# Idle matmuls on TensorE in the waits of a two-layer perceiver kernel

**Profile.** How to read it: one execution, slowest core, us unless ns; L and a number is a source line. 1 busy time by engine, 2 the same in 40 slices (tenths; PEclk the granted TensorE clock), 3 DMA queues, 4 the chain that set the end, 5 groups by cost and what they waited for, 6 DMA issues and landing times.

```text
span 555.6 us, 8928 instructions
## 1 busy us (share of the span) xinstructions
PE 461.4 (83%) x2945; PEld 346.3 (62%) x2945; DVE 414.9 (75%) x1020; ACT 299.3 (54%) x565; POOL 99.7 (18%) x104
## 2 busy tenths in 40 slices
PE   5784479999999999547685979999885579999996
PEld 2342356777877777333343968888774447777774
DVE  3479867677777775767888796778767658888886
ACT  4244134566777665333233567765652227777774
POOL 1011002112221120170000121332200022222220
PEclk9978566999999999775898899999996659999999
DMA  8951000111101100000010000000001010111101
GB/s 312 408 233 57 0 1 1 57 57 58 58 4 53 57 15 2 0 1 1 1 38 1 3 1 2 2 1 2 1 2 40 0 38 1 65 48 38 38 2 38
DMA packets 7569, 24.11 MB, mean 43 GB/s; under 512 B 790, under 2 KB 3014, under 8 KB 7404
## 3 DMA queue, kind: packets, MB, share of 16 engines
q1 hardware_dynamic: 7532, 23.63, 11.6%
HBM read 23.11 MB, written 0.52 MB: 43 GB/s over the span
## 4 chain that ended last, share of the span: by engine, by line
PE 58%; DVE 21%; issue 8%; ACT 7%; DMA 3%; SPq 2%; POOL 1%; DVEq 0%; ACTq 0%; POOLq 0%
PE pair L338 13%; PE pair L339 13%; PE pair L340 13%; DMA arena<-in_zT 3%; PE turn L332 2%; DVE arena L1625 2%; PE pair L722 1%; PE turn L507 1%; DVE Y L1271 1%; DVE work L1447 1%; PE turn L338 1%; PE pair L648 1%; DVE st L1248 1%; PE pair L700 1%; ACT YT L846 1%
## 5 line engine op out<-in xcount | busy, mean ns | idle before, releaser
L338 PE MATMUL pair<-yTh,wh 128*128 128x512 f32 x134 | 65.5, 489 | 3.3 <-ACT work L932 3.3
L1733 DVE TENSOR_TENSOR pair<-work,turn 128x512 f32<-128x512 f32 x64 | 44.4, 696 | 18.0 <-ACT work L1097 16.3
L1097 ACT ACTIVATE work<-pair,vec 128x512 f32<-128x512 f32 x64 | 44.1, 689 | 25.5 <-PE pair L340 19.8
L339 PE MATMUL pair<-yTl,wh 128*128 128x512 f32 x134 | 55.7, 415 | 0.0
L340 PE MATMUL pair<-yTh,wl 128*128 128x512 f32 x134 | 55.3, 412 | 0.0
L1481 DVE TENSOR_TENSOR pair<-work,pair 128x512 f32<-128x512 f32 x48 | 33.3, 694 | 25.3 <-PE pair L340 22.1
L1152 POOL TENSOR_TENSOR wl<-wraw,wh 128x512 fp32r<-128x512 f32 x24 | 31.1, 1301 | 116.5 <-ACT wh L868 116.5
L932 ACT ACTIVATE work<-pair 128x512 f32<-128x512 f32 x64 | 38.3, 598 | 17.5 <-PE pair L340 16.6
L956 ACT ACTIVATE ph<-pair 128x512 fp32r<-128x512 f32 x48 | 28.7, 599 | 23.3 <-DVE pair L1481 23.1
L338 PE MATMUL pair<-ph,wh 128*128 128x512 f32 x96 | 39.1, 407 | 2.4 <-DVE pl L1501 2.3
L340 PE MATMUL pair<-ph,wl 128*128 128x512 f32 x96 | 38.4, 400 | 0.0
(11 more groups left out here) (295 smaller groups left out, 1168.4 us busy)
## 6 DMA issues: line engine op xcount, KB each, us to landing
wraw<-in_w SPq DMA_DIRECT2D x8, 768.0 KB, 4.3
arena<-in_zT SPq DMA_DIRECT2D x8, 514.0 KB, 10.8
arena<-in_z SPq DMA_DIRECT2D x8, 512.0 KB, 11.5
wraw<-in_w SPq DMA_DIRECT2D x7, 512.0 KB, 3.3
mat<-in_mat SPq DMA_DIRECT2D x1, 2312.0 KB, 18.6
row<-in_row SPq DMA_DIRECT2D x1, 576.0 KB, 18.0
X<-in_x SPq DMA_DIRECT2D x1, 512.0 KB, 4.1
arena<-in_w SPq DMA_DIRECT2D x1, 512.0 KB, 3.9
```

The source lines that it names most:

```text
L338: pe.matmul(out, ah, bh, start=start, stop=False)
L339: pe.matmul(out, ah, bl, start=False, stop=False)
L1097: act.activation(act_out[q % 2], UP1[q % 4], ACT.Relu, bias=vec[:, bass.ds(at, 1)])\
L1733: dve.tensor_tensor(UP1[q % 4], act_out[q % 2], bank[h], ALU.mult).then_inc(m["mul"], 1)
```

**Starting point.**

- median of 3 runs: 557.21 us
- lowest and highest: 554.51 and 557.38 us
- the profiled execution: 557.42 us
- its span, first to last instruction: 555.6 us
- TensorE busy: 461.4 us (83%), 2945 matmuls
- VectorE busy: 414.9 us (75%)
- ScalarE busy: 299.3 us (54%)
- GpSimd busy: 99.7 us (18%)
- mean granted clock of TensorE: 0.889

**Reference program.**

```
x = x + xattn_mlp(ln(x), ctx)        # cross attention with gelu
x = x + rwkv(ln(x))                  # time mix, a scan over the 32 tokens
x = x + moe0(ln(x))                  # 1 shared + 7 routed experts, top 2, SwiGLU, width 512
x = x + decoder(ln(x), ctx)          # causal self attention, cross attention, feed-forward,
                                     # each with its residual and layer norm
x = x + helical_attn(ln(x))          # 16 heads
x = x + moe1(ln(x))                  # 16 experts, top 3, relu, width 256
```

**Patch.** A helper `idle(n, b)` issues `n` matmuls of zeros: the zero weights `zerob` against the first 512 columns of `g3b`, into PSUM bank `b`, which at that place no engine reads before something else overwrites it. Each is complete in itself (`start` and `stop`), waits for nothing and signals nothing. They stand in TensorE's program ahead of instructions that wait: 168 of them in 21 bursts. One wait is added, `r_er` ahead of router 0, so that bank 7 has been read by ACT before the first burst writes it. No other instruction is added, removed or moved on any engine.

```diff
+            def idle(n, b):
+                for k in range(n):
+                    pe.matmul(bank[b], zerob[:, :], g3b[:, 0:HN], start=True, stop=True)
...
                 def first_gates():
                     shared_value(3)
                     for q in range(3):
+                        if q:
+                            idle(2, 7)
                         gate(0, q)
+                    idle(8, 7)
...
                 for h in range(2):
                     pe.matmul(acc[h], zerob[:, :], g3b[:, h * HN:(h + 1) * HN], start=True, stop=False)
+                idle(28, 5)
                 turn_gates(3 * NE1, 1)
...
             pe.wait_ge(const_ready, 1)
+            pe.wait_ge(r_er, 2)
             first_values, first_gates, main = moe0()
             for h in range(2):
+                if h == 1:
+                    idle(7, 7)
                 pe.wait_ge(r_rw, h + 1)
                 for i in range(HT):
                     last = pe.matmul(blk(MIXED_OUT[h], i), blk(rw(h), i), mcol("Wo"), start=True, stop=True)
                 last.then_inc(r_out, 1)
                 if h == 1:
                     first_values()
+                idle((19, 8)[h], 7)
                 n = turn4(lambda i: Y[:, h * HT + i, :])
+                idle(2, 7)
                 pe.wait_ge(feat_ready, n)
                 logits("router", NE0 - 1, 0, range(h * HT, (h + 1) * HT))
...
             for h in range(2):
+                idle((7, 5)[h], 5)
                 n = turn4(lambda i: Y[:, h * HT + i, :])
+                idle(2, 5)
                 pe.wait_ge(feat_ready, n)
...
             for h in range(2):
+                idle((3, 8)[h], 5)
                 n = turn4(lambda i: blk(sprob(h), i))
+                idle(2, 5)
                 pe.wait_ge(feat_ready, n)
...
                 if t == NT:
+                    idle(16, 2)
                     turn_half(0)
 
-            pe.wait_ge(feat_ready, turn_half(0))
+            idle(18, 5)
+            n = turn_half(0)
+            idle(2, 5)
+            pe.wait_ge(feat_ready, n)
             cross(1, other_turns)
...
+            idle(7, 5)
             turn_results(1)
+            idle(2, 5)
             project_out(1)
             for h in range(2):
                 if h == 1:
                     pe.wait_ge(h_x, 2)
+                    idle(10, 5)
                 n = turn4(lambda i: Y[:, h * HT + i, :])
+                idle(2, 5)
                 pe.wait_ge(feat_ready, n)
                 logits("gate", NE1, 1, range(h * HT, (h + 1) * HT))
             moe1()
```

**Forecast.** Between the full-clock expert loops, TensorE and VectorE work in turns, so low-clock products that VectorE waits for count in full. Gains of 3.4 + 2.3 + 1.6 + 3.05 = 10.35 from 557.42 gave 547.0 us, range 541.5 to 553.

**After the run.** The edit saved 1.5% of the run time.

The changed kernel takes **549.22 us** (median of 5 runs, 543.52 to 551.86) where the kernel before, run beside it, takes 556.27 (554.51 to 557.38): a ratio of 0.985, with a 95% interval of 0.981 to 0.988. (One of the five, 551.86, counts as a slow run; the ratio is of the fast runs and so is not the quotient of the two medians, 0.987.) The forecast was 547.0 with a range of 541.5 to 553. The profiled execution of after is its fastest, 543.52 us with a span of 541.7; the other four had mean granted clocks of 0.952 to 0.960, this one 0.972.

What follows compares the result with a forecast made beforehand.

Steps and rivals of the forecast that it cites:

- Zeros and the clock: Zero matmuls raise the clock: router 0's 19 start cold and it comes up part of the way through; 4.4 to 8.2 us.
- The slower rival: All bursts: zeros don't lift the clock, each idle matmul costs 0.43 us and TensorE comes late; 578 us, chance 0.11.
- Router 0, 3.4 us: Router 0: second `Wo` product gives 0.92, VectorE's wait for logits 0.58, first expert matmuls 1.95; sum 3.4 us.
- Self attention, 1.35 us: Decoder's self attention: the second half's faster transposes and scores count, the first half's are hidden; 1.35 us.
- Into the cross attention, 0.95: Cross attention's start: VectorE's wait of 0.65 us goes, and 0.3 comes off its later wait of 1.29.
- Feed-forward, 1.6: Feed-forward's start: 16 idle matmuls hold the clock through the norm; faster first products and last weighted sum give 1.6 us.
- Router 1, 2.05 ahead of the gates: Router 1 before its gates: net 1.0 us from transposes and L772, then 1.05 from second-half transposes and VectorE's logits wait.
- Behind them, 1.0: Gates, biases and first experts after router 1: clock falls again behind the 28; 1.0 us taken from 0 to 4.7.
- The sum: Whole kernel: router 0, self and cross attention, feed-forward and router 1 save 3.4 + 2.3 + 1.6 + 3.05 = 10.35 us.
- Held throughout: Rival: the gap behind the 28 doesn't drop the clock and the cross attention keeps it; 543 us, chance 0.25.
- Half held: Rival: clock also falls in small gaps bursts leave; mainly the product right behind each burst gains; 552.5 us, chance 0.15.
- Hidden: Rival: TensorE's gain ends as longer waits, since VectorE sets the pace; 556 us, chance 0.04.

Runs made afterwards that it cites:

- the second profile: The changed kernel run once more, unaltered, and profiled again: 548.23 us, ratio 0.989.

**Where the prediction was right and where wrong.**

The direction and the range were right; the forecast of 547.0 was 2.2 us short of the median. By its own steps:

**Zeros and the clock.** Right. The burst of 19 starts at 0.50 and the clock is at 1.00 from 58 us, 4 us into it; the following 14 us are at full clock with idle rows between the turns. The slower rival is gone. The three kernels with one part each show the same: with router 0's bursts 0.97 from 58 to 72 us, without them 0.51 and 0.50. The Trainium skill, page "TensorE: Matmul & The Clock Gate", Part 1, has the clock gate follow how busy the array has been, and speaks of zero operands only for its limiter by peak current. The trace agrees with the first; on the second no run here says anything.

**Router 0, 3.4 us.** Right in mechanism. Second `Wo` product and VectorE's wait were to give 1.50: the row from the second `Wo` product to the gates fell by 1.58 in both profiles, and no wait is left ahead of VectorE's first step (L1368 at 73.62 in after follows its predecessor directly). The experts' first matmuls were to give 1.95; that row fell by 2.23 and 2.16. What the sum left out is that the burst of 7 can itself run at the low clock, the overrun that the prediction named as a sign of error: 0.6 us in one profile of two. In the profiles it did so behind the longer waits that the burst of 19 left (1.21 us and more). The prediction had 6.54 us free and a burst of 4.4 to 8.2, and counted only what comes late, not what ends early.

**Self attention, 1.35 us.** This step failed: 22.05 became 22.13 and 21.85. The step that was wrong is that the second half's products count in full up to the next norm's result. They counted up to its first step (1.27 and 1.54 us sooner, 1.35 forecast), and GpSimd took 1.34 back. The prediction asked what TensorE's faster products meet next, and looked at VectorE's norm without asking why two of its steps of 128x4 took 0.60 and 1.00 us when others take 0.16. It was there to be read in the trace of before: two neighbouring rows, one on VectorE and one on GpSimd, that end together.

**Into the cross attention, 0.95.** 1.11 and 1.02. The wait of 0.65 has gone; that of 1.29 is still 1.08, and 0.62 in the second profile.

**Feed-forward, 1.6.** 1.52 and 1.53, of which L669 gives 1.10.

**Router 1, 2.05 ahead of the gates.** 2.36 and 1.44. The clock did fall, behind the 1.96 us ahead of the last turn of weights, the burst of 7 took 2.43 us (1.6 to 3.0 forecast) and the turn behind it comes 0.16 later than before, measured from the last turn of weights (413.80 - 408.32 against 424.10 - 418.78); 0.4 had been taken. VectorE's wait of 0.60 has gone. **Behind them, 1.0:** 1.08 and -0.15. The gap was forecast at about 2 us and was 2.34, and the clock fell behind it, as taken. The 1.0 was taken as a part of a range from 0 to 4.7; one profile gave it and the other gave nothing, so that the first fits so well is luck.

**The sum.** 10.35 us, against 9.7 and 7.1 in the two profiles and 7.05 and 7.5 in the medians. Of the 3.3 us that are missing, the self attention is 1.2 in the second profile, router 1 is 0.6 ahead of its gates and 1.15 behind them, and router 0 is 0.3. In the last two the clock stood at 0.50 for longer than the sum had taken. That most runs lose it there isn't shown: two executions of this kernel were profiled.

**The rivals.** Held throughout (543) looks confirmed by the first profile's 543.52, and isn't: 4.2 us of that lie in two stretches without a burst, and the clock fell at 437. Half held (552.5) is in part what the second profile shows: most products behind bursts ran fast, but the clock fell behind a wait that a burst left in router 0. Hidden (556) held in just one place, the self attention, with GpSimd and not VectorE's own work as the cover.

What stays open is why the clock comes up sooner in one execution than in another, and with it where its falls land. The start of the program varies most (52.09 to 56.28 us to the first `Wo` product, with no burst there); whether it sets where the later falls land was not tried.

**What to carry to other kernels.**

Where TensorE works in turns with another engine, filling its waits with idle matmuls is worth what the slow products on the path cost, and a burst helps its own stretch only; size it so that it fits the wait at full clock and leaves no gap behind it. One size need not do both: the same 19 matmuls took 6.31 us in one execution and left waits of over 1 us in others, and idle matmuls ahead of a product that is ready cost time, too. Before counting a gain, look at the durations of the engine that is late next: a small step that takes several times its usual time is a wait that no semaphore shows, and will not shrink with the work ahead of it. A change that acts on the clock needs two profiles of the same kernel, since one may show several microseconds that are luck.

**What the runs showed of the hardware.**

- Rows of zeros on a zero weight matrix raise the granted clock from 0.50 to 1.00: 0.50 from 52 to 58 us, 1.00 from 58 on, in the middle of 19 such matmuls; without them it reads 0.50 or 0.51 from 58 to 72.
- The clock can fall in a gap or some time behind it. Before, it fell between 246 and 246.5, in the 4.93 us ahead of the turn at 249.61. But in after the gates' turn behind 2.34 us of idle time still took 0.63 us, and the clock was at 0.50 from 437, 2.1 us after the turn had begun. In the second profile the gap was 1.46 us, ahead of the transposes at 61.50 (0.66 us, fast), and the clock was at 0.50 from 64. So a fast first row behind a gap doesn't show that the gap did no harm, which is how the prediction had read the 0.66 at 74.43; the logits right behind it, at 75.78, took 1.87 us, in after 1.06.
- Dense fp32 matmuls on 48 rows ran slow behind that gap (3.37 and 3.78 us for four) and fast where the clock was held (1.12 for two, twice, with three idle matmuls ahead of each pair). In no profile did the clock come up during them. Whether they alone would hold it was not tried.
- A step of VectorE on 128x4 numbers takes 0.16 us, and 0.6 to 1.75 beside a subtraction on GpSimd, to the end of GpSimd's instruction. Larger steps in the same place (statistics of 128x128, 0.87 us for four) took as long as elsewhere.
